# Squares of the queries as a rounded part and a rest in the feature product of a decoder layer

**Profiler page.** The page is one execution under the profiler, slowest core; times in us unless marked ns, Lnnn a source line. Parts: engine busy times, 40 slices in busy tenths (PEclk is TensorE's granted clock), DMA queues, the critical chain, the costliest instruction groups (busy, mean ns, idle before and its releaser), DMA issues.

```text
span 676.9 us, 15999 instructions
## 1 busy us (share of the span) xinstructions
PE 650.4 (96%) x6208; PEld 497.4 (73%) x6209; DVE 418.1 (62%) x948; ACT 293.0 (43%) x555; POOL 229.6 (34%) x242
## 2 busy tenths in 40 slices
PE   9989999989999999998899999999999999999996
PEld 8878888865566666667566778888866666666885
DVE  5555456326678667786659987444455455553688
ACT  2434444446555656541363233332325454544421
POOL 4122224000105432341110028777605656566100
PEclk9999999999999999999989999999989999999998
DMA  7951111100301001111011004942234445452793
GB/s 244 316 235 46 45 44 44 44 3 1 112 19 64 32 32 64 62 63 54 11 62 63 1 31 130 369 157 102 88 94 150 157 140 166 144 169 82 285 362 126
DMA packets 41890, 74.67 MB, mean 110 GB/s; under 512 B 6448, under 2 KB 29936, under 8 KB 40816
## 3 DMA queue, kind: packets, MB, share of 16 engines
q1 hardware_dynamic: 34336, 55.76, 24.1%
q0 software_dynamic: 6528, 17.90, 7.4%
q10 hardware_dynamic: 976, 0.33, 0.3%
HBM read 33.91 MB, written 31.67 MB: 97 GB/s over the span
## 4 chain that ended last, share of the span: by engine, by line
PE 59%; DVE 16%; POOL 11%; issue 6%; SPq 3%; DMA 2%; ACT 2%; DVEq 0%; POOLq 0%; ACTq 0%
PE pO L834 17%; PE pK L834 14%; PE pF L834 11%; POOL slots_x L560 10%; PE pT L834 10%; PE pT L1318 3%; PE pT L1048 2%; DVE ARENA L1397 2%; DVE X L1921 2%; DVE ln_st L1387 1%; PE pF L1339 1%; DMA YROW<-in_yrow 1%; PE pT L854 1%; DVE WQO L1651 1%; DMA XN<-slots_x 1%
## 5 line engine op out<-in xcount | busy, mean ns | idle before, releaser
L834 PE MATMUL pO<-SPLIT 128*128 128x256 f32 (+2 forms) x600 | 93.1, 303 | 4.8 <-DVE SPLIT L1655 2.6
L834 PEld LDWEIGHTS pO<-SPLIT 128*128 128x128 f32 (+1 forms) x600 | 82.4, 190 | 13.8 <-issue 3.4
L560 POOL DMA_INDIRECT slots_x<-XN,SLOT x64 | 68.3, 1067 | 63.9 <-DVE SLOT L1778 44.7
L475 POOL TENSOR_SCALAR ln_ve<-ln_mv 128x4 f32<-128x4 f32 x24 | 7.2, 302 | 231.3 <-DVE ln_mv L1391 216.1
L834 PE MATMUL pT<-SPLIT 128*128 128x256 f32 (+1 forms) x480 | 74.9, 308 | 1.6 <-DVE XT L1426 1.6
L834 PEld LDWEIGHTS pT<-SPLIT 128*128 128x128 f32 x480 | 65.1, 190 | 12.2 <-issue 5.3
L834 PE MATMUL pK<-ARENA,XN 128*64 x288 | 67.2, 387 | 0.9 <-DVE XT L1871 0.3
L834 PE MATMUL pK<-SPLIT 128*128 128x512 f32 x252 | 66.1, 397 | 0.0
L772 ACT CAST SPLIT<-WQO 128x512 fp32r<-128x512 f32 (+1 forms) x42 | 26.1, 621 | 82.4 <-DVE WQO L1651 81.6
L834 PEld LDWEIGHTS pK<-ARENA,XN 128*64 128x64 f32 x288 | 38.5, 139 | 22.9 <-issue 6.3
L834 PE MATMUL pF<-SPLIT 128*128 128x512 f32 x210 | 53.4, 390 | 0.0
(11 more groups left out here) (237 smaller groups left out, 1451.4 us busy)
## 6 DMA issues: line engine op xcount, KB each, us to landing
slots_x<-ARENA SPq DMA_DIRECT2D x13, 720.0 KB, 7.4
XN<-slots_x SPq DMA_DIRECT2D x18, 520.0 KB, 3.7
XN<-ARENA SPq DMA_DIRECT2D x8, 512.0 KB, 3.4
XT<-ARENA SPq DMA_DIRECT2D x8, 512.0 KB, 3.1
ARENA<-in_wgu SPq DMA_DIRECT2D x2, 2048.0 KB, 16.0
XN<-rows_y SPq DMA_DIRECT2D x4, 1024.0 KB, 8.7
ARENA<-rows_y SPq DMA_DIRECT2D x4, 1024.0 KB, 17.0
X<-in_x SPq DMA_DIRECT2D x7, 512.0 KB, 6.9
```

Source lines behind the costliest of these rows:

```text
L560: pool.indirect_dma_start(pairs_x, bass.IndirectOffsetOnAxis(ap=SLOT[:, j, t:t + 1], axis=0), XN3T[:, t, 2 * j:2 * j + D + 2], None).then_ ...
L834: return pe.matmul(out_, lhsT, rhs, start=start, stop=stop, **kw)
```

**Old kernel.**

| | before |
|---|---|
| median of 3 runs | 675.81 us (674.58 to 676.78) |
| profiled execution: own time, span | 678.73 us, 676.9 us |
| granted TensorE clock, mean | 0.992 of full speed |
| TensorE matmul busy | 650.4 us (96%) |
| TensorE weight load busy | 497.4 us (73%) |
| VectorE busy | 418.1 us (62%) |
| ScalarE busy | 293.0 us (43%) |
| GpSimd busy | 229.6 us (34%) |

**Task.**

```python
def _apply_kernel(x, orf):                      # x: 4 x 16 heads x 1024 x 16, orf: 64 x 16
    m, d_k = orf.shape
    proj = jnp.einsum('bhld,md->bhlm', x, orf) / d_k ** 0.25
    norm = jnp.sum(x * x, axis=-1, keepdims=True) / (2.0 * math.sqrt(d_k))
    return (jnp.exp(proj - norm) + EPS) / math.sqrt(m)
q_phi = _apply_kernel(q, orf)
k_phi = _apply_kernel(k, orf)
kv = jnp.einsum('bhlm,bhld->bhmd', k_phi, v)
num = jnp.einsum('bhlm,bhmd->bhld', q_phi, kv)
den = jnp.einsum('bhlm,bhm->bhl', q_phi, jnp.sum(k_phi, axis=2))
out = (num / den[..., None]).transpose(0, 2, 1, 3).reshape(B, L, D) @ Wo.T + bo
```

**Patch.** For the chunks behind the first, ScalarE copies the squares, rounded to the reduced precision, to `SQH`, and VectorE writes the rest `QSQ - SQH` to `SQL`, in the place of `QSQ`. TensorE then multiplies the constant block, whose entries are exact in the reduced precision (`RPN`), with both parts, in two products of that precision instead of one in fp32. The first chunk stays as it was. The scratch of the router's logits moves from `ARENA` to the bias buffer `BOR`, which is free by then, as `SQH` lies where it was.

```diff
-        LGT = ARENA[:, 1024:1152]
+        LGT = BOR[:, 0:P]
+        b0 = q0 + 2 * KD * D + 2 * D
+        RPN = SPLIT[:, b0 + P:b0 + 2 * P]
+        SQH = SPLIT[:, 1024:2048].rearrange("p (k n) -> p k n", k=KD)
+        SQL = SPLIT[:, 0:1024].rearrange("p (k n) -> p k n", k=KD)
...
+            def squares_hi(c):
+                act.wait_ge(q_sq, 2 * c)
+                act.copy(r32(SQH), QSQ).then_inc(q_sq, 1)
...
                     act.copy(r32(WOH), WO).then_inc(wo_hi, 1)
+                    act.wait_ge(bo_in, CH)
+                    act.copy(r32(RPN), RP[:, 1, :]).then_inc(wo_hi, 1)
                 inverse(c, 0)
                 inverse(c, 1)
+                if c < CH - 1:
+                    squares_hi(c + 1)
...
             def q_feat(c, m):
                 if m == 0:
-                    pe.wait_ge(q_sq, c + 1)
                     if c == 0:
+                        pe.wait_ge(q_sq, 1)
                         pe.wait_ge(k_exp, 8 * CH)
+                    else:
+                        pe.wait_ge(wo_hi, 2)
+                        pe.wait_ge(sq_lo, c)
...
-                for w in range(2):
+                lin = XT[:, m, c * CT:c * CT + CT]
+                parts = [(RP[:, 0, :], lin)] + ([(RP[:, 1, :], QSQ[:, m, :])] if c == 0 else
+                                                [(r32(RPN), r32(SQH[:, m, :])), (r32(RPN), r32(SQL[:, m, :]))])
+                for n, (w, src) in enumerate(parts):
                     for i in range(4):
                         rows = slice(32 * i, 32 * i + 32)
-                        src = QSQ[rows, m, :] if w else XT[rows, m, c * CT:c * CT + CT]
-                        last = mm(pQ[i][:, :], RP[rows, w, :], src, start=(w == 0), stop=(w == 1), skip_group_check=True,
-                                  tile_position=(32 * i, 0))
+                        last = mm(pQ[i][:, :], w[rows, :], src[rows, :], start=(n == 0), stop=(n == len(parts) - 1),
+                                  skip_group_check=True, tile_position=(32 * i, 0))
...
+            def squares_lo(c):
+                dve.wait_ge(q_sq, 2 * c + 1)
+                dve.tensor_tensor(r32(SQL), QSQ, SQH, ALU.subtract).then_inc(sq_lo, 1)
...
                 if e >= 0:
                     softmax_prob(e)
+                if c < CH - 1:
+                    squares_lo(c + 1)
```

More of the change, by code:

```diff
@@ L310, in decoder_layer @@
         q_ps, q_lin, q_sq = sem("q_ps"), [sem("q_lin0"), sem("q_lin1")], sem("q_sq")
+        sq_lo = sem("sq_lo")
         qf_ps, q_exp = sem("qf_ps"), sem("q_exp")
```

**Outcome.** The kernel now needs 0.57% more time.

| | before | after |
|---|---|---|
| median of 5 runs | 675.81 us (674.58 to 678.52) | 680.28 us (678.22 to 681.96) |
| profiled execution: own time, span | 678.73, 676.9 us | 680.28, 678.5 us |
| TensorE matmul busy | 650.4 us (96%) | 642.8 us (95%) |
| VectorE busy | 418.1 us (62%) | 425.3 us (63%) |
| ScalarE busy | 293.0 us (43%) | 298.8 us (44%) |

The kernel became slower: ratio 1.0057, 95% interval 1.0037 to 1.0077, or 2.5 to 5.2 us. TensorE is busy 7.6 us less and the kernel still takes longer.

A forecast was written before the change was run, and what follows sets the result against it. TensorE, busy 96%, was taken to be held up by VectorE's nearly gapless row in the query-chunk stage. About +1 us (full chunks), +2.2 (first chunks) and -0.4 (last) gave about +3: 678.7 us, range 675.5 to 681.2.

The forecast's parts named there:

- The wait forecast: At a full chunk's transposes: TensorE waits for VectorE's logits copy, as 0.6 us of slack meets 1.3 us more.
- The product gets 0.4 us cheaper, 14 times: Product with the squares on TensorE: two reduced-precision passes replace two fp32 passes of 0.97 us, 5.6 us gained in all.
- ScalarE's copy does no harm: ScalarE's queue in each chunk: an added copy of about 1.1 us finds room there.
- In a full chunk the transposes come 0.7 us later and the second product gives back 0.4: net +0.2 to +0.3: Four full chunks: VectorE's subtraction delays TensorE's transposes, the first product gains nothing; about 1 us lost in all.
- The first chunks lose 2.2 us, as there is no slack: Chunks 1 to 3: TensorE waits for VectorE's subtraction at once, together +2.2 us.
- the three steps: Chunk 1's first product: +1.2 less 0.8 us; chunk 2's transposes: 1.3 us later less 0.4; chunk 3's likewise.
- The last chunk gives back 0.4: Last chunk of the query stage: 0.4 us is gained back.
- The sum, +3 us: Whole stage of eight query chunks: about 3 us longer, and nothing behind the stage takes it back.
- The way to the other side, that VectorE's queue bends around the extra step: VectorE's queue in the stage: no wait forms, the whole 5.6 us is kept, about 670 us; faster was given 0.10.

**Why the prediction was right.**

The kernel became slower, by 0.57% (0.37 to 0.77%) in one set of runs and 0.37% (0.16 to 0.58%) in another, and the time forecast, 678.7 us with a range of 675.5 to 681.2, held the measured 680.28. The main cause: from the residual addition of the attention to the logits copy VectorE works with no gap of over 0.2 us, and the new subtraction of the rest stands in this row ahead of the normalize and the logits copy, on which TensorE's next transposes wait; at the transposes of the four full chunks, in which all parts of the pipeline are at work, TensorE now waits 3.3 us in all, where it did not wait before. With the subtraction left out the kernel took 671.94 us, ratio 0.9909. With all of it kept and two other subtractions, whose result is needed later, moved behind the normalize and the logits copy, it took 672.17 us, ratio 0.9909. Both are faster than the kernel before; the change as made is slower. The wait forecast, TensorE's for VectorE, is the one measured. That the time also lay in the range owes something to the range's width: the stage lost 2.2 us and not 3, and the medians lie 4.5 us apart in the first set of runs and 2.7 in the second.

Point by point:

- **The product gets 0.4 us cheaper, 14 times.** Measured: 1.93 us became 1.54, so 0.39. A reduced-precision pass was put at 0.25 us from the group mean. In the trace of the kernel before one fp32 product on the four tiles is two instructions 0.43 us apart, 0.86 us, or 0.97 us up to the next group; the two reduced-precision products in its place take 0.39 us less, so 0.24 to 0.29 us each, 27 to 30% of it. The Trainium skill, "FP8 and Floating Point Precision", TensorE Precision Notes, says that true fp32 takes four passes through the array. With one pass for a reduced-precision product that is a quarter, and the trace comes near it.
- **ScalarE's copy does no harm.** It took 1.03 us per chunk (1.1 forecast), and without the subtraction, copies kept, TensorE had no wait between 200 and 298 us.
- **In a full chunk the transposes come 0.7 us later and the second product gives back 0.4: net +0.2 to +0.3.** The mechanism held, the size was too large. From the output projection, which opens a chunk here, to the transposes it took 16.44 us before and 16.92 after, +0.48, and from there to the next projection 4.68 and 4.26, -0.42. Net +0.1 per chunk, +0.4 for the four, where about 1 was forecast. The term that was mis-sized is the subtraction: it was taken as 1.3 us, the span of two smaller ones, but the next step starts 1.13 us behind its start (284.75 to 285.88). Of the difference, 0.1 us is that the pair too takes only 1.20 us from its start to the next step (281.30 to 282.50), and the rest is that one instruction does the work of two. Its duration has a mean of 1.216 us. The Trainium skill, "VectorE: DVE Perf Modes", section The TRN2 errata, gives (N + 151)/0.96 ns for an fp32 `tensor_tensor` add of N elements; worked out from it, the estimate for 1024 is 1.224 us, and the trace's mean agrees. By that form one instruction of 1024 has the fixed part once, and two of 512 have it twice.
- **The first chunks lose 2.2 us, as there is no slack.** Measured +1.83 up to the output projection of chunk 2. The first product of chunk 1 waited 1.52 us for the subtraction, where it had waited 0.20, and the transposes of chunk 2 waited 2.13 us for VectorE, where they had waited 1.22. From one output projection to the next the three steps, in chunks 1, 2 and 3, cost 0.54, 0.57 and 0.72 us; forecast were 0.4, 0.9 and 0.9.
- **The last chunk gives back 0.4.** This step missed: from chunk 6's output projection to the first product of the shared expert it took 15.87 us before and 15.79 after. No product with the squares stands there; all 14 had been counted with the chunks ahead, so this 0.4 was counted twice, and what remains of that stretch ends in a wait for VectorE in both kernels (1.29 and 1.22 us).
- **The sum, +3 us.** The stage lost 2.2 us in the trace; without the step counted twice the terms forecast would be +3.2. The medians differ by 4.5 us, the ratio says 2.5 to 5.2 us, and that of a second set of runs 1.1 to 3.9 us. Only the first of the two intervals lies a little above 2.2. A single trace is not sure to 2 us outside the stage: two traces of the changed kernel have 146.45 and 144.73 us ahead of it and 369.7 and 371.1 behind it, and over the six traces of all kernels the time outside it lies between 512.7 and 516.8 us, with granted clocks of 0.96 to 1.00 between 320 and 500 us. Inside the stage, 20 us at a granted clock of 0.91 cost about 1.5 us in one trace. That a part of the loss is a steady one outside the stage was not shown, nor is it ruled out at 1 us or so.
- **The way to the other side, that VectorE's queue bends around the extra step.** It does not by itself: the four waits at the full chunks' transposes are in both traces of the change. It does when the order is changed by hand, and then the stage is 3.6 us shorter than before. Of that, 0.9 us lies at the end of the stage, where no subtraction of the squares stands, so it belongs to the new order alone and not to the cheaper products. The time named for this way, about 670 us, was near the 672 us measured with the new order and without the subtraction.

The two halves don't add. With the copy and the subtraction kept and the fp32 product put back, the stage took 5.7 us more than before, so the extra work alone costs 5.7. Without the subtraction it took 4.3 less, so the cheap products alone give 4.3. Together they made +2.2 and not +1.4: in each full chunk, where TensorE waits at the transposes anyway, the first of the two cheap products only makes the wait longer. Most of its 0.39 us is seen in the waits, 3.3 us for four with the cheap products and 2.0 with the fp32 ones.

**What to carry to other kernels.**

An engine at 62% of the span can be full in the stretch that counts: before moving work to it, look from the last thing it waited for to the first thing that waits for it, and compare the slack there (0.6 us here) with the cost of the step. If the slack is short, look in the same queue for steps whose result is needed later: to move 1.28 us of them behind the step that others wait for turned a loss of 0.4 to 0.6% into a gain of 0.9%, with the same work on every engine. Such a move can pay by itself, so it belongs in a run of its own on the kernel before, which was not made here. Saved time on the busiest engine counts only between its own waits; what it saves ahead of a wait for another engine is lost.

**What the runs showed of the hardware.**

- VectorE overlaps successive subtractions a little: the one of 128x1024 has a duration of 1.22 us, and the next began 1.13 us after its start. For a queue without gaps the distance of the starts is the cost, not the duration.
- Products on four tiles of 32 rows run together in reduced precision as in fp32: eight instructions of 512 columns (two products on four tiles) took the place of eight in fp32 in 0.39 us less, with all 8 starting within two groups at 270.83 and 271.46.
- The same kernel's trace showed a stretch at a lower granted clock in one execution (0.91 between 180 and 200 us) and none there in another (1.00), with the same wait of TensorE, 2.13 us, just ahead of it in both. This moved the stage by 1.5 us, two thirds of the difference to be explained.
